# The first token block of a QKV projection: V tiles ahead of Q and K

## The edit

V weights are the first two weight tiles in the load order (`W_ORDER`), Q and K follow. In block 0 TensorE does the four V tiles before Q and K, each after the split of its own token tile. The V accumulators swap places (`v_bank`), since one of them is used for transposes in the beginning. ScalarE's four V copies of block 0 move from the end of the block to places among the affines and the first weight casts.

```diff
--- before.py
+++ after.py
@@ -205,6 +205,12 @@
         def turn0_bank(q):
 
             return (tr[:, 0:NB], tr[:, NB:2 * NB], modp[:])[q % 3]
+
+        W_ORDER = list(range(MT, MW)) + list(range(MT))
+
+        def v_bank(tt):
+
+            return vp[(tt + 1) % 2]
 
         def mod_place(b, m):
 
@@ -271,7 +277,7 @@
             def load_w(m):
                 if m >= 2:
                     pool.wait_ge(w_split, m - 1)
-                pool.dma_start(wraw[m % 2], w_src[m]).then_inc(w_loaded[m % 2], 16)
+                pool.dma_start(wraw[m % 2], w_src[W_ORDER[m]]).then_inc(w_loaded[m % 2], 16)
 
             for m in range(AHEAD + 2):
                 load_w(m)
@@ -301,7 +307,7 @@
         def _(act):
             def weights_hi(m):
                 act.wait_ge(w_loaded[m % 2], 16 * (m // 2 + 1))
-                nc.scalar.copy(w[0][:, m], wraw[m % 2]).then_inc(w_hi, 1)
+                nc.scalar.copy(w[0][:, W_ORDER[m]], wraw[m % 2]).then_inc(w_hi, 1)
 
             def root(t):
                 act.wait_ge(var_done, t + 1)
@@ -320,7 +326,7 @@
                 act.wait_ge(v_acc, t + 1)
                 if t >= 2:
                     act.wait_ge(v_stored[t % 2], 16 * (t // 2))
-                nc.scalar.copy(vo[t % 2][:], vp[t % 2][:, 0:VW]).then_inc(v_evac, 1)
+                nc.scalar.copy(vo[t % 2][:], v_bank(t)[:, 0:VW]).then_inc(v_evac, 1)
                 act.wait_ge(v_evac, t + 1)
                 act.dma_start(v_dram[t * P:(t + 1) * P, :], vo[t % 2][:]).then_inc(v_stored[t % 2], 16)
 
@@ -337,8 +343,12 @@
             affine(1)
             affine(2)
             weights_hi(2)
+            v_out(0)
             affine(3)
+            v_out(1)
             weights_hi(3)
+            v_out(2)
+            v_out(3)
             for b in range(QB):
                 for t in range(BT):
                     if b == 0:
@@ -347,7 +357,7 @@
                     if b + 1 < QB:
                         root((b + 1) * BT + t)
                         affine((b + 1) * BT + t)
-                for t in range(BT):
+                for t in range(BT if b else 0):
                     v_out(b * BT + t)
             for i in range(2):
                 act.wait_ge(v_stored[i], 16 * TT // 2)
@@ -359,7 +369,7 @@
 
             def weights_lo(m):
                 v.wait_ge(w_hi, m + 1)
-                nc.vector.tensor_tensor(w[1][:, m], wraw[m % 2], w[0][:, m].bitcast(F32),
+                nc.vector.tensor_tensor(w[1][:, W_ORDER[m]], wraw[m % 2], w[0][:, W_ORDER[m]].bitcast(F32),
                                         ALU.subtract).then_inc(w_split, 1)
 
             def norm_tile(t):
@@ -524,24 +534,29 @@
 
             def values(b):
                 if b == 0:
-                    pe.wait_ge(w_split, MW)
+                    pe.wait_ge(w_split, MV)
                 for t in range(BT):
                     tt = b * BT + t
+                    pe.wait_ge(h_split, tt + 1)
+                    if tt == 1:
+                        pe.wait_ge(aff_done, 3)
                     if tt >= 2:
                         pe.wait_ge(v_evac, tt - 1)
                     for k in range(FT):
                         for n, (a, z) in enumerate(TERMS):
-                            ins = nc.tensor.matmul(vp[tt % 2][:, 0:VW].rearrange("p (m c) -> p m c", c=P),
+                            ins = nc.tensor.matmul(v_bank(tt)[:, 0:VW].rearrange("p (m c) -> p m c", c=P),
                                                    hT[b % 2][z][:, k, t * P:(t + 1) * P], w[a][:, MT:MW, k, :],
                                                    start=(k == 0 and n == 0), stop=(k == FT - 1 and n == 2))
                     ins.then_inc(v_acc, 1)
 
             for b in range(QB):
+                if b == 0:
+                    values(0)
                 pe.wait_ge(h_split, BT * (b + 1))
                 for p, m in enumerate(sequence(b)):
                     cc = b * MT + p
                     if b == 0:
-                        pe.wait_ge(w_split, m + 1)
+                        pe.wait_ge(w_split, MV + m + 1)
                     if cc >= QKB:
                         pe.wait_ge(qk_evac, cc - QKB + 1)
                     for k in range(FT):
@@ -566,7 +581,7 @@
                         modulation(b, p, wmod_12[i % 2], (wmod_loaded[i % 2], 16 * (i // 2 + 1)))
                     if mod_place(b, FT - 1) is not None and p == FT:
                         modulation_T(b)
-                if b < QB - 1:
+                if 0 < b < QB - 1:
                     values(b)
 
     return {"acc": (qk_acc, QB * MT), "evac": (qk_evac, QB * MT), "v_evac": (v_evac, TT), "stored": qk_stored,
```

## The computation

```python
mod = (_silu(L0_c) @ L0_wmod).reshape(L0_c.shape[0], 6, 1, -1)
sa, ca, ga, sb, cb, gb = (mod[:, 0], mod[:, 1], ...)
h = _layernorm(x, axis=-1) * (1 + ca) + sa        # x: 1 x 2048 x 1024
x = x + ga * _L0_attn_ref(h, Wq, Wk, Wv, Wo, bo)  # ga, gb: kept at least 0.25 in size
h = _layernorm(x, axis=-1) * (1 + cb) + sb
x = x + gb * _L0_ffn_ref(h, w_gate, w_up, w_down)
...
q = (x @ Wq.T)...   # in _L0_attn_ref, x is h: 32 heads of 32
k = (x @ Wk.T)...   # 8 heads of 32
v = (x @ Wv.T)...   # 8 heads of 32
```

## Baseline

| | |
|---|---|
| time, median of 3 runs | 3554.69 us (3553.94 to 3558.27) |
| profiled execution, own time | 3555.32 us |
| profiled execution, span | 3553.4 us |
| granted clock, mean | 0.987 |
| TensorE matmul busy | 3458.6 us, 97% |
| VectorE busy | 2274.3 us, 64% |
| ScalarE busy | 1589.2 us, 45% |
| GpSimd busy | 1604.0 us, 45% |

### One profiled run, no edit

How to read it: one execution, slowest core, us unless ns; L and a number is a source line. 1 busy time by engine, 2 the same in 40 slices (tenths; PEclk the granted TensorE clock), 3 DMA queues, 4 the chain that set the end, 5 groups by cost and what they waited for, 6 DMA issues and landing times. The chain is left out here.

```text
span 3553.4 us, 45601 instructions
## 1 busy us (share of the span) xinstructions
PE 3458.6 (97%) x17196; PEld 2311.9 (65%) x17196; DVE 2274.3 (64%) x3738; ACT 1589.2 (45%) x2990; POOL 1604.0 (45%) x695
## 2 busy tenths in 40 slices
PE   6999899999999999999999899899999999998998
PEld 4778455555555555555555388688888888887786
DVE  5545777777777777777777978444444444442727
ACT  3210466666666666666666623222222222214544
POOL 1111488989889989899889800000000000000010
PEclk8999999999999999999999899999999999999999
DMA  6763455655556555656554535511111111013212
GB/s 225 207 190 104 116 118 106 123 114 117 109 117 121 102 123 114 121 104 126 107 110 92 132 127 182 148 30 30 30 30 30 30 30 33 26 41 119 95 64 86
DMA packets 192516, 357.90 MB, mean 101 GB/s; under 512 B 41744, under 2 KB 118800, under 8 KB 172112
## 3 DMA queue, kind: packets, MB, share of 16 engines
q0 software_dynamic: 36256, 199.78, 24.9%
q1 hardware_dynamic: 153776, 153.64, 15.5%
q10 hardware_dynamic: 2304, 2.10, 0.2%
HBM read 160.03 MB, written 60.68 MB: 62 GB/s over the span
## 5 line engine op out<-in xcount | busy, mean ns | idle before, releaser
L952 DVE TENSOR_REDUCE att_chunk_max<-att_scores 128x1 f32<-128x512 f32 x1984 | 1212.8, 682 | 353.4 <-PE att_scores L1020 353.4
L922 ACT ACTIVATE att_exp<-att_scores_T 128x512 f32<-128x512 f32 x2048 | 1049.7, 618 | 500.9 <-PE att_scores_T L1034 428.9
L866 POOL TENSOR_TENSOR att_exp_pair<-att_exp 128x2048 f32<-128x2048 f32 x256 | 1202.1, 4749 | 55.6 <-ACT att_exp L922 55.5
L1045 PE MATMUL att_y_acc<-att_exp,att_v_head 128*32 128x512 f32 x4096 | 499.8, 606 | 0.0
L1409 POOL DMA_DIRECT2D inter_scratch<-gu_inter x84 | 45.4, 540 | 857.8 <-DVE gu_inter L1353 857.8
L1020 PE MATMUL att_scores<-att_kq,att_q_stack 96*128 96x512 f32 x768 | 327.0, 430 | 1.5 <-DVE att_chunk_max L952 0.4
L1020 PE MATMUL att_scores<-att_k_stack,att_q_stack 96*128 96x512 f32 x768 | 325.0, 426 | 0.4
L1034 PE MATMUL att_scores_T<-att_q_stack,att_k_stack 98*128 98x512 f32 x768 | 299.7, 413 | 8.2 <-ACT att_exp L922 8.1
L1034 PE MATMUL att_scores_T<-att_q_stack,att_kq 98*128 98x512 f32 x768 | 296.6, 406 | 0.7 <-ACT att_exp L922 0.7
L1472 ACT ACTIVATE gu_magnitude<-gu_value 128x512 f32<-128x512 f32 x88 | 55.7, 633 | 524.1 <-DVE gu_value L1496 524.1
L1495 DVE TENSOR_TENSOR gu_rounded<-gu_up_acc,gu_rounded 128x512 f32<-128x512 f32 x88 | 60.9, 692 | 335.5 <-PE gu_up_acc L1536 335.5
(11 more groups left out here) (215 smaller groups left out, 6177.5 us busy)
## 6 DMA issues: line engine op xcount, KB each, us to landing
att_exp_pair<-att_exp_pair POOLq DMA_DIRECT2D x128, 1024.0 KB, 7.2
att_q_stack<-q_scratch SPq DMA_DIRECT2D x72, 256.0 KB, 5.8
shared_raw<-in_wd_t POOLq DMA_DIRECT2D x34, 256.0 KB, 3.1
qkv_x_tile<-in_x SPq DMA_DIRECT2D x16, 512.0 KB, 4.7
q_scratch<-qkv_qk_out_hi POOLq DMA_DIRECT2D x32, 256.0 KB, 3.1
q_scratch<-qkv_qk_out_lo POOLq DMA_DIRECT2D x32, 256.0 KB, 4.4
qkv_wqkv_raw<-in_wmod POOLq DMA_DIRECT2D x8, 1024.0 KB, 7.3
qkv_wmod<-in_wmod POOLq DMA_DIRECT2D x8, 1024.0 KB, 7.9
```

What stands on the lines that cost most here:

```text
L866: nc.gpsimd.tensor_tensor(ps[PAIR_SLOT[j]][:], pr[2 * j % NP][:], pr[(2 * j + 1) % NP][:], ALU.add).then_inc(pair_done, 1)
L922: nc.scalar.activation(pr[k % NP][:, h * NB:(h + 1) * NB], stp[bank_of(u, c, GH * k + h)][:], ACT.Exp, scale=INV_SQRT_DH).then_inc(exp_don ...
L952: nc.vector.reduce_max(cmax[c % 2][:, q:q + 1], turn_buffer(u, c, q)[:], AX.X).then_inc(sm_done, steps_done(u, q))
L1045: ins = nc.tensor.matmul(yp[h * DH:(h + 1) * DH, :], vg[c // QB % 2][:, k, :], pr[k % NP][:, h * NB:(h + 1) * NB], start=(k == 0), stop=(k ...
```

## Timing with the edit

New time over old: 0.9965, so close to no change.

| | before | after |
|---|---|---|
| time, median of 7 runs each | 3554.69 us (3550.39 to 3558.27) | 3541.70 us (3537.71 to 3547.82) |
| profiled execution, own time | 3555.32 us | 3541.70 us |
| profiled execution, span | 3553.4 us | 3540.0 us |
| granted clock, mean | 0.987 | 0.990 |
| first modulation matmul of block 1 | 133.0 us | 121.9 us |

The ratio after to before is 0.9965, with a 95% interval of 0.9955 to 0.9975: faster by 13.0 us in the medians. The lead of the changed kernel is 11.1 us at block 1, 9.5 us at the end of the QKV stage, 9.1 us at the last matmul into `att_scores`, 11.2 us at the output projection and 13.3 us from gate and up to the end. So it is made in two places, some 1850 us apart. (`att_scores` holds the scores from which VectorE takes row maxima. The scores for the exps, `att_scores_T`, go on behind its last matmul.)

The account below looks back on a forecast made before the run. TensorE was taken to set the pace where the change acts and until attention; 6.2 us later start, less 2.7 for the clock and 12.6 of V, gave -9.1 us, mostly reaching the end: 3546.0 us, range 3541.5 to 3551.0.

Parts of the forecast that it names:

- The hole is filled, nearly whole: Block 0, TensorE after its last transposes: V tiles fill the 9.30 us idle before the first Q tile, gaining 9.1 us.
- The terms of the sum: Block 0: Q and K start 6.2 us later, full clock gives back 2.7, V behind them saves 12.6: -9.1 us.
- ScalarE's affine of the fourth tile behind the first V copy, just in time: Block 0, ScalarE: affine of tile 3 starts near 50.2 us, its splits end near 55.5, just in time.
- Small new waits for weights, below a microsecond or two: Q/K tiles on TensorE: next weight tiles are needed two tiles sooner after loading, adding waits below a microsecond or two.
- The way to a slower end: Weight casts behind ScalarE's V copies and shorter weight lead stall three Q/K tiles about 4 us each: 3 us loss, 3558.
- Most of the gain should reach the end.: From block 0 onward: TensorE stays the limit until attention, so most of the 9.1 us should reach the kernel's end.

## Review

### Why the prediction was right on the whole, and where it missed

The forecast was 3546.0 us (3541.5 to 3551.0); 3541.70 us was measured, 0.2 us inside the range. It rested on one mechanism: V fills the hole in front of the first Q tile.

The cause of the measured gain has two parts. The larger is the filled hole. TensorE had idled 9.30 us before its first Q matmul; now V starts at 42.90 us and 0.16 us of idle time is left. The smaller part is made at the end of attention, where VectorE and GpSimd hold each other up (told below). With one sum of GpSimd's made to wait there for eight of VectorE's weight splits, in both kernels, they took 3545.52 (before) and 3536.86 us (changed): the change itself, with the end alike in both, is worth 8.7 us. The rest, 4.3 of the 13.0 us, appears only without that wait. Its size is uncertain, as the changed kernel's seven runs lie between 3537.71 and 3547.82 us; the two profiled executions show 4.2 us for the same stretch.

Without the end's part the time would have been 3546.0 us, the forecast itself. That it comes out so even is luck, since two misses cancel: the gain at the hole was put 1.4 us too low, and 1.6 us of it were lost again when the clock fell. That the end of attention would add 4.3 us was not foreseen.

- **The hole is filled, nearly whole.** Right. The sum said 9.1 us; the traces show a lead of 11.1 us at block 1, of which 0.6 was there before the change acts, so 10.5 us. With V put first but held until all four tiles were split, the lead at block 1 was 1.2 us; with two V tiles early it was 4.7 us.
- **The terms of the sum.** It had Q and K start 6.2 us later, 2.7 us back from the clock, and 12.6 us of V gone. Measured: 3.8 us later (55.95 against 52.77, and 0.6 for the early start), 2.8 us back (52.77 to 133.0 less 11.5 of V is 68.7 us, 55.95 to 121.9 is 65.95), and 11.5 us of V gone (115.95 to 127.47). Two prices were off. The V matmul was priced at 0.13 us from a stretch of 120 to 130 us in which Q matmuls had begun at 127.47; V's own step is 0.12 us. And the clock was taken to rise 5.7 us after the first V matmul; it rose after 2.4 us. Together that is 1.4 us.
- **ScalarE's affine of the fourth tile behind the first V copy, just in time.** Right: it ran at 48.03, 2.2 us sooner than forecast, as the clock rose sooner, and V tile 3 waited 0.16 us for its split.
- **Small new waits for weights, below a microsecond or two.** They did not come at all: TensorE waits for no weight tile. The way to a slower end, three stalls of 4 us, didn't occur.
- **"Most of the gain should reach the end."** This step failed, in kind. Of the local gain 1.6 us went right away, in the profiled execution, when the clock fell after a 2.1 us wait near 180 us; with that wait filled it stayed. Then 4.2 us came on top between the last matmul into `att_scores`, from which VectorE takes row maxima (lead 9.1 us), and gate and up (13.3 us). The prediction had treated the 1850 us between as a rigid chain. It is not rigid at its end.

What happens at that end: VectorE splits weights for the output projection, each split reading two SBUF tensors, while GpSimd adds pairs of 128 x 2048 tensors. Alone a split takes 0.6 us; behind a sum it takes about 5 us, behind two 10.4 us. In the kernel before GpSimd's sum started first, at 1969.72 us, the splits at 1970.06, and the first twelve took 45.2 us. In the changed kernel the first eight ran in 4.88 us, but the next four took 33.9 us. The reciprocal of the softmax denominators stands behind the first twelve splits, and SyncE loads the attention output only behind the round trip that it starts. ScalarE's cast of that output stands between exps, so TensorE waits as well: 6.04 us in the kernel before, 9.22 us in the profiled changed one, 0.22 us in the changed kernel with GpSimd made to wait, where the reciprocal came 42.2 us after the last matmul into `att_scores` and not 47.3. So up to the reciprocal the changed kernel was no better off than before (47.3 against 46.0 us). What it gained came behind it: VectorE's last four weight splits took 7.4 us and not 16.6, the split of the attention output was ready sooner, and TensorE waited 0.55 us and not 3.32 for it. The first output projection matmul took 0.80 us, at the lower clock, before, and 0.50 us in the changed kernel. These two lines show TensorE's wait for an exp in the late and in the early case, the changed kernel, and the changed kernel with GpSimd made to wait:

```profile
2021.22 1.28 PE L1049 MATMUL att_scores_T<-att_q_stack,att_k_stack 98*128 98x512 f32 x2 [9.22 <-ACT att_exp L937]
```

```profile
2017.03 0.99 PE L1051 MATMUL att_scores_T<-att_q_stack,att_k_stack 98*128 98x512 f32 x2 [0.22 <-ACT att_exp L939]
```

The Trainium skill, SBUF — State Buffer, section "Who interferes with whom", says that VectorE with two SBUF inputs and GpSimd reading SBUF share one read port under an exclusive lock, that the loser blocks fully, and that issue order decides. The trace of the kernel before agrees: a split of 0.6 us took 4.78 us behind the sum. In the changed kernel the sum's record starts 0.16 us ahead of the splits, and yet the splits ran through at 0.6 us each; there the measurement decides, and a start in the trace is not the taking of the port. With the modulation waits filled VectorE's first split began at 1958.58 us, 1.3 us ahead of GpSimd's sum, and the sum got in behind it and took 4.88 us, so back-to-back splits do not always keep it out. That this lock is the mechanism is the page's reading; the runs show the mutual delay and what the order costs.

Shown: one wait that puts GpSimd's sum behind eight splits makes the kernel before 8.9 us faster, and V first with the hole left in place gained 9.0 us with 1.2 us of it local. In the three traces with an early end (V first with the hole left, two V tiles early, the changed kernel with GpSimd made to wait) the stretch up to gate and up took 267.1 or 267.2 us, against 276.1 before and 271.9 in the changed kernel. These 9.0 and 4.8 us are close to what the wait gained (8.9 and 4.8 us).

Not shown: an early end in a trace of the kernel before, as its one traced execution with the wait (3552.26 us) ended late; and why the changed kernel's late end is 4.2 us shorter than that of before. The eight early splits don't explain it, as with the modulation waits filled the end took 272.1 us without them. Nor is it shown why V first turns the order. In the traces GpSimd's sum starts 0.18 us after VectorE's first row-maximum copy in the kernel before and 0.36 us in the changed one; what carries such a shift through attention was not traced. Nor is it shown that the changed kernel's spread, from 3537.71 to 3547.82 us, is this race: its trace has a slow tail (66.1 us) at the median time, and its fastest runs, at 3537.7, have no trace.

A second race follows the first: with eight splits first, the next four took 28.6 to 28.8 us in the three traces with an early end and 33.9 or 34.1 in the two with a late one. What tells them apart is the ninth split, which got in between two of GpSimd's sums (3.0 to 3.3 us) or did not (7.6 and 7.9 us). The forced wait doesn't settle that one.

### What to carry to other kernels

Work that needs only part of a block belongs in front of work that needs all of it, if its weights can be there: it fills the pipeline's first hole, and the gain is close to the hole's length. A gain of a few microseconds should be read at landmarks along the trace, and not at the end alone: what two engines do to each other 1850 us later can be worth as much as the change. Where VectorE and GpSimd work on SBUF side by side near a stage's end, try setting the order of the two by a wait; here one wait gave 8.9 us in one kernel and 4.8 in the other.

### What the runs showed of the hardware that was not expected

- The time from the first product after an idle stretch to the clock's rise differed by product. With V matmuls first it was 2.4 us in the changed kernel, 3.3 us after 9.39 us of idle time, and 1.3 to 2.8 us in the other three kernels with V first; with Q matmuls first it was 5.8 us in the kernel before, after 9.30 us of idle time, and 6.1 and 6.2 us after 3.0 us. So idle time before doesn't explain it; the cause was not tested.
- Idle time of 3.0 us in front of the first Q matmul sufficed for the clock to fall, once with transposes ahead of it and once with two V tiles. After the 2.1 us wait for the modulation rows, between 179 and 191 us, it fell in two of the traces with V first (0.68 and 0.80 from 180 to 185 us), and not in two others.
- An added wait on GpSimd made the whole kernel 8.9 us faster, though GpSimd is busy for most of the attention stage (1402 of the 1650 us from 300 to 1950 us in the kernel before).
